# Self weights by group, the first reciprocal root on another engine, and a rearranged order

**Profiler page.** One profiled execution on the slowest core, in us unless ns is written; L12 is line 12 of the kernel. 1 busy time (PEld: TensorE's weight loads), 2 busy tenths in 40 slices (PEclk: granted clock), 3 DMA queues, 4 the chain that ended last, 5 costly groups with the idle time before them and its releaser, 6 DMA issues. The chain is left out here.

```text
span 405.4 us, 9965 instructions; the slowest of 8 cores (402.2 to 405.4 us)
## 1 busy us (share of the span) xinstructions
PE 368.5 (91%) x3040; PEld 316.9 (78%) x3040; DVE 343.8 (85%) x1429; ACT 266.7 (66%) x871; POOL 211.4 (52%) x354
## 2 busy tenths in 40 slices
...
## 3 DMA queue, kind: packets, MB, share of 16 engines
...
## 5 line engine op out<-in xcount | busy, mean ns | idle before, releaser
L458 POOL TENSOR_TENSOR s_sm<-s_sm,s_rinv 128x512 f32<-128x512 f32 x64 | 67.3, 1076 | 23.1 <-DVE s_rinv L912 23.1
L621 ACT ACTIVATE s_sm<-s_sm,s_nm 128x256 f32<-128x256 f32 x128 | 63.5, 505 | 4.9 <-DVE s_nm L903 4.7
L903 DVE CUSTOM_DVE_ANT_0 s_sm<-s_ps,s_mb 128x256 f32<-128x256 f32 x128 | 47.6, 418 | 5.7 <-PE s_ps L1123 3.3
L1522 ACT ACTIVATE w_raw<-w_raw,nmx 128x120 f32<-128x120 f32 x112 | 42.5, 383 | 8.1 <-DVE nmx L1751 7.0
L635 ACT ACTIVATE s_pt<-s_ps 128x512 f32<-128x512 f32 x64 | 36.9, 595 | 9.6 <-PE s_ps L1123 8.6
L1895 PE MATMUL x_ps<-x_x2th,wh 128*128 128x256 f32 (+1 forms) x136 | 39.8, 293 | 1.7 <-DVE x_x2tl L1630 1.7
L1895 PE MATMUL x_ps<-x_x2tl,wh 128*128 128x256 f32 (+1 forms) x136 | 38.4, 282 | 0.0
L1895 PE MATMUL x_ps<-x_x2th,wl 128*128 128x256 f32 (+1 forms) x136 | 38.3, 281 | 0.0
L1123 PE MATMUL s_ps<-idn,s_sm 128*128 128x128 f32 x256 | 37.7, 278 | 0.6 <-DVE s_nm L903 0.5
L1464 POOL TENSOR_TENSOR x_hrl<-x_hf,x_hrh 128x256 fp32r<-128x256 f32 x32 | 22.8, 738 | 25.8 <-ACT x_hrh L1578 25.5
L944 PE MATMUL s_ps<-s_pt,s_va 128*64 128x256 f32 x256 | 34.5, 391 | 1.8 <-DVE s_nm L903 1.1
...
## 6 DMA issues: line engine op xcount, KB each, us to landing
...
```

Of the source, the lines that this page charges most:

```text
L458: nc.gpsimd.tensor_tensor(two, two, rinv[:, u % DEEP, 2 * j:2 * j + 2].unsqueeze(2) .broadcast_to([P, 2, L]), ALU.mult).then_inc(pr_ready[ ...
L621: ins = nc.scalar.activation(sm[:, u % DEEP, h, :], sm[:, u % DEEP, h, :], ACT.Exp, bias=nm[:, u % DEEP, h:h + 1], scale=-1.0, accum_out=r ...
L903: ins = nc.vector.tensor_tensor_reduce(out=sm[:, u % DEEP, h, :], in0=fb.bank(s)[:, i * L:(i + 1) * L], in1=mb[:, t, :], scale=-SCALE, sca ...
L1522: ins = nc.scalar.activation(lm[:, t, h, :], lm[:, t, h, :], ACT.Exp, bias=nmx[:, t, h:h + 1], scale=-1.0, accum_out=sm[:, t, h:h + 1])
```

**Starting point.**

| | us |
|---|---|
| median of 3 runs (406.19 to 407.66) | 407.13 |
| the profiled execution's own time | 407.14 |
| its span, slowest core | 405.4 |
| PE busy (TensorE) | 368.5 (91%) |
| DVE busy (VectorE) | 343.8 (85%) |
| ACT busy (ScalarE) | 266.7 (66%) |
| POOL busy (GpSimd) | 211.4 (52%) |

**Task.**

```python
x = x + attn(layernorm(x))         # 16 query heads, 4 key heads of 64
x = x + xattn(layernorm(x), ctx)   # 16 heads over 120 context rows
x = x + ffn(layernorm(x))          # 8 experts, the best 2 of each row

# attn: q, k with rotary tables, v gated
q, k, v = x @ Wq, x @ Wk, x @ Wv;  v = v * sigmoid(x @ Wvg + bvg)
I = einsum(sigmoid(x @ Wwi), sigmoid(einsum(x @ Wqi, x @ Wki) + bi))
idx = top_k(I, 64)                 # each row attends to 64 keys
out = softmax(q . k[idx] / 8) @ v[idx]
out = out * sigmoid(x @ Wog + bog)
return out @ Wo
```

**Change tried.** The columns of the projection weights are laid out by group, and those of the output gate by pair of tiles, so that each lies together. The projections come in four pieces of 768 columns, one for each group, in place of three of 1024, which makes ten pieces. Each projection of batch 0 waits for the pieces up to its own group's, and each gate stage for those up to its own. The three rounds on the first batch's reciprocal root run on VectorE, three operations each; the other batches' stay on GpSimd. The rest of x is fetched behind the last piece of the self weights. Both orders are rearranged from end to end; only their first lines are shown.

```diff
 SELF_ORDER = ordered("""
-    a_ns.0.0 a_ns.0.1 a_ns.0.2 a_norm.0 a_ns.0.3 a_ns.0.4 a_xn.0 w_split.0.0 w_split.0.1 a_xt.0 w_split.0.2 a_vg.0.0
-    w_split.0.3 w_split.0.4 a_wt.0 a_iq.0 a_ik.0 a_vg.0.1 a_s0.0.0 a_s0.0.1 a_si.0.0 a_ns.1.0 a_th.0.0.0 a_s0.0.2
-    a_ns.1.1 a_th.0.0.1 a_s0.0.3 w_split.0.5 b_pj.0.0.0 a_m0.0.0 b_pj.0.0.1 a_r0.0.0 a_m0.0.1 w_split.0.6 a_s1.0.0
-    a_r0.0.1 a_s1.0.1 a_m0.0.2 b_pj.0.1.0 a_s1.0.2 a_r0.0.2 a_s1.0.3 a_m0.0.3 a_th.0.1.0 a_m1.0.0 a_r0.0.3 a_si.0.1
...
+    a_ns.0.0 a_ns.0.1 a_ns.0.2 a_ns.0.3 a_ns.0.4 a_norm.0 a_xn.0 w_split.0.0 a_xt.0 a_wt.0 w_split.0.1 w_split.0.2
+    w_split.0.3 a_ik.0 a_iq.0 w_split.0.4 a_vg.0.0 a_vg.0.1 b_pj.0.0.0 a_s0.0.0 a_th.0.0.0 a_s0.0.1 a_s0.0.2
+    a_s0.0.3 a_m0.0.0 a_si.0.0 a_th.0.0.1 w_split.0.5 b_pj.0.0.1 a_r0.0.0 w_split.0.6 a_m0.0.1 a_r0.0.1 a_s1.0.0
+    a_m0.0.2 a_s1.0.1 w_split.0.7 a_th.0.1.0 b_pj.0.1.0 a_r0.0.2 a_s1.0.2 a_norm.1 a_m0.0.3 a_s1.0.3 a_ns.1.0
+    a_m1.0.0 a_th.0.1.1 a_r0.0.3 a_r1.0.0 a_ns.1.1 a_m1.0.1 a_ns.1.2 a_m0.0.4 a_r1.0.1 a_ns.1.3 a_m1.0.2 a_ns.1.4
...
...
                                                      pt[:, :, :, :].rearrange("p a b c -> p (a b c)"),
                                                      g1t[:, :, :].rearrange("p a b -> p (a b)")) for n in range(2)]
-        chunks = [(O_IDX, O_VG), (O_VG, O_PJ - O_VG)] + [(o, min(CH, N_W1 - o)) for o in range(O_PJ, N_W1, CH)]
+        chunks = [(O_IDX, O_VG), (O_VG, O_PJ - O_VG)] + [(o, CT * NPJ) for o in range(O_PJ, O_OG, CT * NPJ)]\
+            + [(o, CH) for o in range(O_OG, N_W1, CH)]
         def halved_chunks(eng, n):
...
                     sp.dma_start(idn[:, :], ident).then_inc(const_in, 16)
                     sp.dma_start(cst[:, :], k1).then_inc(const_in, 16)
                     sp.dma_start(cs[:, :, :, :], rope).then_inc(const_in, 16)
-                if n == len(stage) - 1:
-                    sp.dma_start(x1[:, 1:batches, :, :].rearrange("p b t c -> p (b t) c"),
-                                 rows[:, 1:batches, :, :].rearrange("p b t c -> p (b t) c")).then_inc(rest_in, 16)
+            sp.dma_start(x1[:, 1:batches, :, :].rearrange("p b t c -> p (b t) c"),
+                         rows[:, 1:batches, :, :].rearrange("p b t c -> p (b t) c")).then_inc(rest_in, 16)
             for n in range(W2_PARTS):
...
                     link(nc.gpsimd.tensor_copy(both.kr["h"], both.kf))
                     nc.gpsimd.tensor_tensor(both.kr["l"], both.kf, both.kr["h"].bitcast(F), ALU.subtract)\
                         .then_inc(both.kr_ready, 1)
-                elif kind in ("a_norm", "x_norm", "y_norm"):
+                elif kind in ("a_norm", "x_norm", "y_norm") and (k or kind != "a_norm"):
...
             for s in stages:
                 kind, k, a = s[0], s[1], s[2:]
-                if kind == "w_split":
+                if kind == "a_norm":
+                    if k == 0:
+
+                        dve.wait_ge(guess, NG)
+                        for n in range(3):
+                            link(nc.vector.tensor_tensor(nt[:, :], rstd[:, :], rstd[:, :], ALU.mult))
+                            link(nc.vector.scalar_tensor_tensor(nt[:, :], nt[:, :], -0.5, var[:, :], ALU.mult, ALU.mult))
+                            i = nc.vector.scalar_tensor_tensor(rstd[:, :], nt[:, :], 1.5, rstd[:, :], ALU.add, ALU.mult)
+                            if n < 2:
+                                link(i)
+                            else:
+                                i.then_inc(rstd_ready, 1)
+                elif kind == "w_split":
                     n, = a
...
                     j, = a
                     if k == 0:
-                        weights_here(O_WO)
+                        weights_here(O_OG + (j + 1) * CT * 2 * P)
                     fa.wait_drained(pe, ("a_xt", k))
                     fb.wait_free(pe, s)
                     for i in range(2):
-                        ins = project(fb.bank(s)[:, i * L:(i + 1) * L], weight(O_OG, H * D, (2 * j + i) * P, P),
+                        ins = project(fb.bank(s)[:, i * L:(i + 1) * L], weight(O_OG + j * CT * 2 * P, 2 * P, i * P, P),
                                       lambda m, c: xnt[m][:, k % 2, c, :], CT)
                     fb.filled(ins, s)
                 elif kind == "b_pj":
                     g, t = a
                     if k == 0:
-                        weights_here(O_OG)
+                        weights_here(O_PJ + (g + 1) * CT * NPJ)
                     fa.wait_drained(pe, ("a_xt", k))
                     fb.wait_free(pe, s)
                     fb.filled(project(fb.bank(s)[:, 0:NPJ], lambda m, c: xnt[m][:, k % 2, c, t * P:(t + 1) * P],
-                                      weight(O_PJ, G * NPJ, g * NPJ, NPJ), CT), s)
+                                      weight(O_PJ + g * CT * NPJ, NPJ, 0, NPJ), CT), s)
                 elif kind == "b_kx":
                     g, = a
...
 CROSS_ORDER = ordered("""
-    c_ns.2.0 c_e.0.2.0 c_e.0.2.1 c_p.0.0.0 c_e.0.3.0 c_p.0.0.1 c_p.0.1.0 c_e.0.3.1 c_r.0.0 c_ct.1 c_p.0.1.1
-    c_p.0.2.0 c_xb.0 c_kv.1 c_p.0.2.1 c_v.0 c_re.0.0 c_kb.1.0 c_p.0.3.0 c_re.0.1 c_r.0.1 w_down.0.0 c_kb.1.1
...
+    c_e.0.2.0 c_re.0.0 c_p.0.0.0 c_p.0.0.1 c_ns.2.0 c_r.0.0 c_e.0.2.1 c_p.0.1.0 c_p.0.1.1 c_ns.2.1 c_kv.1 c_v.0
+    c_e.0.3.0 c_xb.0 c_ct.1 c_kb.1.0 c_re.0.1 c_p.0.2.0 c_p.0.2.1 c_e.0.3.1 c_p.0.3.0 c_r.0.1 w_down.0.0 c_rb.0.0
...
     for g in range(G):
         q, kv = slice(g * RG * D, (g + 1) * RG * D), slice(g * D, (g + 1) * D)
-        groups += [halves(a["Wq"][:, q]), a["Wk"][:, kv], a["Wv"][:, kv]]
+        groups.append(tiles(np.concatenate([halves(a["Wq"][:, q]), a["Wk"][:, kv], a["Wv"][:, kv]], 1)))
     w1 = [tiles(np.concatenate([halves(a["Wqi"]), a["Wki"], a["Wki"]], 1)), tiles(np.concatenate([a["Wvg"], a["Wwi"]], 1)),
-          tiles(np.concatenate(groups, 1)), tiles(a["Wog"]), tiles(a["Wo"])]
+          *groups, *[tiles(w) for w in np.split(a["Wog"], HT // 2, 1)], tiles(a["Wo"])]
     k1 = [everywhere(a["bvg"]), everywhere(a["bi"]), a["bog"].reshape(HT, P).T]
     half = np.arange(0, D, 2, dtype=np.float32) / np.float32(D)
```

More of the change, by code:

```diff
@@ new lines @@
+    w_split.0.3 a_ik.0 a_iq.0 w_split.0.4 a_vg.0.0 a_vg.0.1 b_pj.0.0.0 a_s0.0.0 a_th.0.0.0 a_s0.0.1 a_s0.0.2
+    a_s0.0.3 a_m0.0.0 a_si.0.0 a_th.0.0.1 w_split.0.5 b_pj.0.0.1 a_r0.0.0 w_split.0.6 a_m0.0.1 a_r0.0.1 a_s1.0.0
+    a_m0.0.2 a_s1.0.1 w_split.0.7 a_th.0.1.0 b_pj.0.1.0 a_r0.0.2 a_s1.0.2 a_norm.1 a_m0.0.3 a_s1.0.3 a_ns.1.0
+    a_m1.0.0 a_th.0.1.1 a_r0.0.3 a_r1.0.0 a_ns.1.1 a_m1.0.1 a_ns.1.2 a_m0.0.4 a_r1.0.1 a_ns.1.3 a_m1.0.2 a_ns.1.4
+    a_r0.0.4 w_split.0.8 a_r1.0.2 a_m0.0.5 a_si.0.1 b_qx.0.0 a_m1.0.3 a_r0.0.5 b_og.0.0 a_r1.0.3 a_m0.0.6 a_r0.0.6
@@ new lines @@
+    a_m1.0.4 a_r1.0.4 b_og.0.1 b_kx.0.0 w_split.0.9 a_m1.0.5 b_pj.0.1.1 a_m0.0.7 a_r0.0.7 a_r1.0.5 a_xn.1 b_og.0.2
+    b_pj.0.2.0 b_s.0.0 a_m1.0.6 b_og.0.3 b_mk.0.0 a_r1.0.6 b_m.0.0.0 a_xt.1 b_m.0.0.1 a_m1.0.7 b_qx.0.1 b_e.0.0
+    b_pj.0.2.1 b_kx.0.1 a_r1.0.7 a_vg.1.0 b_mk.0.1 b_n.0.0 b_s.0.1 b_m.0.1.0 b_m.0.1.1 a_iq.1 a_wt.1 a_ik.1 a_ns.2.0
+    b_e.0.1 b_n.0.1 a_vg.1.1 b_m.0.2.0 b_pj.0.3.0 b_m.0.2.1 b_s.0.2 b_qx.0.2 b_kx.0.2 a_s0.1.0 b_t.0.0.0 b_m.0.3.0
+    a_si.1.0 b_m.0.3.1 b_n.0.2 a_th.1.0.0 b_e.0.2 b_s.0.3 b_t.0.0.1 a_s0.1.1 b_t.0.1.0 b_e.0.3 a_ns.2.1 b_pj.0.3.1
@@ new lines @@
+    b_g.0.0 b_s.0.4 b_m.0.4.0 b_m.0.4.1 b_n.0.3 b_o.0.0 a_th.1.0.1 b_t.0.1.1 a_ns.2.2 b_t.0.2.0 a_s0.1.2 a_ns.2.3
+    b_pj.1.0.0 b_t.0.2.1 b_o.0.1 a_s0.1.3 b_h.0.0 b_g.0.1 b_e.0.4 b_m.0.5.0 b_s.0.5 a_m0.1.0 b_qx.0.3 b_n.0.4
+    b_m.0.5.1 a_r0.1.0 b_h.0.1 a_norm.2 a_ns.2.4 a_th.1.1.0 b_kx.0.3 b_g.0.2 b_t.0.3.0 a_si.1.1 a_th.1.1.1 b_o.0.2
+    b_pj.1.0.1 a_s1.1.0 b_e.0.5 a_s1.1.1 b_og.1.0 b_s.0.6 b_t.0.3.1 a_m0.1.1 b_t.0.4.0 b_m.0.6.0 b_n.0.5 b_s.0.7
+    b_t.0.4.1 b_o.0.3 a_s1.1.2 a_r0.1.1 b_m.0.6.1 a_m0.1.2 b_h.0.2 a_s1.1.3 b_e.0.6 b_m.0.7.0 a_m1.1.0 a_r0.1.2
@@ new lines @@
+    b_m.0.7.1 b_o.0.4 b_g.0.3 b_n.0.6 a_r1.1.0 a_m0.1.3 b_g.0.4 a_m1.1.1 b_t.0.5.0 a_r0.1.3 b_h.0.3 b_og.1.1
+    a_r1.1.1 a_m0.1.4 a_m1.1.2 a_r0.1.4 a_xn.2 b_t.0.5.1 b_pj.1.1.0 b_e.0.7 b_h.0.4 a_m0.1.5 b_o.0.5 b_t.0.6.0
+    b_g.0.5 a_r0.1.5 a_m0.1.6 b_n.0.7 b_kx.1.0 b_qx.1.0 a_r1.1.2 b_pj.1.1.1 a_m1.1.3 a_xt.2 a_r0.1.6 a_r1.1.3
+    b_g.0.6 a_m0.1.7 b_h.0.5 a_m1.1.4 b_t.0.6.1 b_pj.1.2.0 a_r1.1.4 b_o.0.6 a_m1.1.5 a_r1.1.5 a_r0.1.7 b_og.1.2
+    a_iq.2 b_mk.1.0 a_ik.2 b_t.0.7.0 a_vg.2.0 b_s.1.0 a_wt.2 b_m.1.0.0 b_m.1.0.1 b_t.0.7.1 b_pj.1.2.1 a_si.2.0
@@ new lines @@
+    a_m1.1.6 b_qx.1.1 b_kx.1.1 b_g.0.7 b_h.0.6 a_th.2.0.0 a_vg.2.1 b_h.0.7 a_r1.1.6 a_m1.1.7 b_o.0.7 a_r1.1.7
+    b_mk.1.1 a_ns.3.0 b_w1a.0 a_ns.3.1 b_n.1.0 b_pj.1.3.0 b_e.1.0 b_s.1.1 b_w1b.0 b_m.1.1.0 b_m.1.1.1 b_pj.1.3.1
+    a_th.2.0.1 b_qx.1.2 b_e.1.1 b_m.1.2.0 b_m.1.2.1 b_t.1.0.0 b_s.1.2 a_ns.3.2 a_s0.2.0 b_og.1.3 a_s0.2.1 a_ns.3.3
+    b_n.1.1 a_ns.3.4 b_e.1.2 a_s0.2.2 b_m.1.3.0 b_n.1.2 a_s0.2.3 b_s.1.3 b_m.1.3.1 b_qx.1.3 b_kx.1.2 b_t.1.0.1
```

(35 more changed lines are left out.)

81 lines of the change are left out of this document (40 added, 41 removed).

**Outcome.** The edit hardly moved the run time (-0.48%).

The changed kernel takes 405.34 us (median) where the kernel before, on the same chips, takes 407.23 us. The ratio is 0.9952, with a 95% interval of 0.9938 to 0.9966: 1.9 us faster, and clear of noise. The profiled execution took 404.69 us; its spans by core are 400.3 to 402.9 us (402.2 to 405.4 before). TensorE's busy time stays at 368.3 us over 3040 matmuls (368.5 before), so no work was saved; it was moved.

A forecast was written before the change was run, and what follows sets the result against it. The prediction took TensorE to bound the kernel from 40 us on, leaving certain gains only at the start: 407.1 - 0.9 - 1.5 = 404.7, plus 0.2, gave 404.9 us, range 401.0 to 409.0.

The forecast's parts named there:

- the pieces: At the start: a group's projection fills gaps ahead of the scores, the gate needs only its own piece; 1.5 us saved.
- the late x: At the start: the rest of x arrives later, but VectorE needs it only past 20 us; nothing charged.
- the root: Before the first normalisation: VectorE takes 1.8 us where GpSimd held the path 3.3; 1.5 us saved, 0.9 counted.
- the extra piece: On ScalarE and GpSimd: one more piece to convert and split; 0.2 us added.
- a rearranged order: Through the whole kernel: counted against the gain, its effect on the hand-over to the second stage could not be sized.
- The bound: From 40 us on the core waits for TensorE, busy 58.14 of the 60 us from 40 to 100, at full clock.
- half-speed stretch: Behind the gap at the gate's start: part of it was counted as saved within the 1.5 us for the pieces.
- The rival: In self-attention or at the hand-over: rearranged order opens TensorE waits of some 4 us, about 409.5 us; slower given 0.23.

**Why the prediction was right in its time, and where its terms were off.**

The main cause of the 1.9 us is the first reciprocal root on VectorE: with its refinement back on GpSimd alone the kernel took 406.66 us instead of 405.34, 1.3 us more, and ended self-attention no earlier than the kernel before (at 249.01 us, before 248.89, the changed kernel 247.18; mean of the cores). The new order of the second stage (cross-attention and the experts; the first stage is self-attention) costs 1.7 us: with the second order of before put back alone the kernel took 403.61 us, 3.6 us under the 407.2 us of before. That leaves, worked out from these times and not run alone, 2.3 us for the pieces with their waits, the new first order and the late x together (1.9 - 1.3 + 1.7).

Taken together these 2.3 us do not come from the start, where the prediction had looked for them. The second batch's transposed rows, an early point, are rounded 3.3 us earlier than before (40.45 against 43.77 us), 1.5 of them by the root. But from there to the end of self-attention the kernels with the new first order took 206.4 to 207.1 us and those with the old one 204.9 to 205.1, so that the other 1.8 us are gone at its end. What the first order wins is the hand-over to the second stage: from the end of self-attention to the first experts' input 24.8 us with the new first and the old second order, against 26.8 to 27.1 with both old. With both new it is 26.3. Whether the loss inside self-attention and the gain at the hand-over are one trade, work moved from the one place to the other, was not tried.

Where the order behind it is the same, a lead arrives nearly whole. The root's 1.5 us at the second batch's rows are 1.4 at the last tile; in the old orders the late fetch of x costs 5.1 us at the first of these points and 4.8 at the last. TensorE is busy for 194.61 and VectorE for 184.16 of the 200 us from 40 to 240, which leaves little idle time in which a lead could be lost.

The forecast was 404.9 us: less 0.9 us for the root and 1.5 us for the pieces, plus 0.2 us for the extra piece, with nothing for the late x, and a rearranged order that was named but not priced. Point by point:

- The bound was right for self-attention: TensorE is full there from 40 us on (VectorE, which the forecast did not name, nearly as much). It was read from the stretch up to 100 us only, and does not hold at the hand-over. There, from 265 to 275 us, TensorE was busy for 6.50 of 10 us in the kernel before, at a granted clock of 0.52. So there were gains to be had behind the start too.
- The root was priced at 1.5 us, cut to 0.9 because the first transposes also wait for the tables' transfer. The 1.5 us was right: nine linked VectorE operations take 1.8 us (5.55 to 7.31), a step of 0.20 us from one start to the next, where twelve on GpSimd took 3.3. The cut was wrong on seven of the eight cores. In the kernel before the tables had landed near 8.8 us (issued at 2.68, 6.1 us to landing) and the normalised rows were done only at 9.60, so the rows ended that wait, though the row read for the forecast names the tables. In the changed kernel the transposes start at 8.19 instead of 9.74 on that core. Only on core 5, where the tables landed near 8.7, did they hold the transposes up, until 8.75 with the rows done at 8.00. The Trainium skill, "VectorE: DVE Perf Modes", in its section on the TRN2 errata, gives (N+151)/0.96 ns for a float32 sum of two tensors; for two elements that is an estimate of 159 ns, and the trace agrees with 0.16 us for a product of two tensors.
- The pieces were priced at 1.5 us for themselves. The step that failed is to price them apart from the order, and to take a gain ahead of 40 us as kept. With the root on GpSimd, pieces and orders together were 1.8 us ahead at the second batch's rows and not ahead at the end of self-attention. With the old pieces put back in the new order the kernel took 410.25 us, 4.9 us more: TensorE then stands 3.43 us for a projection that the new order puts ahead of the scores. With the old orders and the new pieces, root and an early fetch of x it took 409.24 us, slower than before, because the split of the tenth piece, which had to be given a place in the old order, then delays the next group's rotary sums (the rotation of its queries and keys, on GpSimd): TensorE waits 4.00 us for them instead of 2.35, and its granted clock is 0.54 from 40 to 45 us where it was 1.00. As run, each half alone is a loss.
- Part of the half-speed stretch behind the output gate's gap was counted as saved. It was not: the gate still waits for its split, and the granted clock is 0.76 from 19.7 to 30 us and 0.90 from 30 to 40, against 0.83 and 0.84. Worked out from these, the clock takes 3.5 us of those 20 in the changed kernel and took 3.4 before. The stretch came earlier with everything else.
- The late x was charged nothing. Right in the new order (405.58 us with the early fetch put back, no difference), and only there: in the old order the late fetch costs 5.4 us (414.62 against 409.24), since VectorE reaches the second batch's statistics 4.84 us before x has landed.
- The 0.2 us for the extra piece were taken alone by no run.
- The rival was that the rearranged order opens new waits of some 4 us in self-attention or at the hand-over. It was true in part. In self-attention the new first order gives back what it had won at the start. In the second stage TensorE's three waits at the second batch's softmax sum to 4.64 us with the new second order and 3.20 us with the old, the half-speed stretch behind them is longer, and from the first to the second experts' input it takes 37.05 us instead of 35.70. The second order's part is 1.7 us of the time. It was put into the range and not into the sum.

So the sum met the time by luck: 2.2 us were counted, for the root and the pieces at the start. The runs show 1.3 us for the root, 2.3 us for pieces, first order and late x together, won at another place than was said, and 1.7 us lost by a second order at which nothing was counted. Of the pieces and the first order, what each would be worth with the other fitted to it stays open. So does what the new second order costs behind the first order of before; it was only taken back under the new start.

On the splits the Trainium skill, "GPSIMD Engine Reference", section "Engine selection", says that elementwise operations with two inputs run about two times slower on GpSimd than on VectorE. The trace agrees: the 768-column split took 1.85 us on GpSimd and 0.96 us on VectorE. In the changed kernel GpSimd has six of the ten splits, two of about 1.85 us and four of about 2.4 us. The output gate starts right behind one of them (26.23 us), and the rotary sums stand behind them in GpSimd's order, so the place of each split in that order decides how long TensorE waits.
